# Adapter products in two groups of four, idle transposes and a new order of every engine's queue in a fused adapter and feed-forward kernel

## The chip, the cores and the metric

The kernel runs on one core of a Trainium2 chip. The metric is device time in microseconds (us) of one execution; lower is better. Five engines run their own queues in order: PE (matrix products, with PEld loading the stationary operand), DVE (vector), ACT (scalar), POOL (gpsimd) and SP, which here only issues DMAs. They meet at semaphores.

## The reference

The input x has 16 sequences ("tiles") of 128 rows by 256 columns. Each tile uses one of 8 adapters. All is float32:

```python
def cond(x, W, A, Bm, s, idx):                 # one low-rank adapter per tile
    H = einsum('btd,od->bto', x, W)
    xa = einsum('btd,brd->btr', x, A[idx])     # rank 16
    return H + einsum('btr,bor->bto', xa, Bm[idx]) * s[idx][:, None, None]

def bit_linear(x, w):                          # row-wise 8-bit x, ternary w
    xq = clip(round(x * sx), -128, 127) / sx   # sx = 127 / max(max|x| of the row, 1e-5)
    wq = clip(round(w * sw), -1, 1) / sw       # sw = 1 / max(mean|w|, 1e-5)
    return einsum('bsh,oh->bso', xq, wq)

y = cond(...)
a = bit_linear(y, w_up) * square(relu(bit_linear(y, w_gate)))   # 1024 wide
a = a * rsqrt(mean(a*a) + 1e-6) * subln_weight
out = x + bit_linear(a, w_down)
```

## The kernel before

**Tiling.** One tile is one sequence: 128 rows on the 128 partitions. The order of work is not left to a scheduler: each engine has one queue, written out by hand call by call, with the waits that it needs between the calls. Most buffers between steps exist twice (index t modulo 2). PSUM holds one gate bank pair, one up bank pair, and one bank each for y, z, o and q.

**Start stage (to about 25 us).** SP issues all loads at once: `first` (two tiles of x and the adapters' A), `second` (W, A, B), then gate, up and down weights in halves, x and the residual. PE runs 14 idle transposes of the identity (`stay_warm`, L1021), `times_a` (the two first tiles times A), and the eight adapter products `lora(n)` (L1032): A times B of adapter `lora_of[n]`, 32 rows of the array each, into the bank `lora_ps[n]`. DVE adds W to each (`add_weights`, L617) and so makes `w_eff`, one full matrix per adapter. Tiles 0 and 1 don't wait for that and use `project_early` (L1038, L1039). The weights are made ternary in these steps, for gate (n=0), up (1), down (2) and each half h: `sum_abs` (mean of the absolute values), `total` on PE (L1054), `mean` on DVE, which gives the scale `w_inv`, then `scale_weights` (times the scale, plus a constant that rounds), `round_weights` (minus the constant) and `clip`. Before the change the scaling of gate and up is POOL's (L237), the roundings are ACT's (L362) and DVE's, and the clips of gate and up DVE's (L637).

**Per tile.** `project` (PE, L1049) gives y; DVE finds its largest absolute value (`largest_y`, L594) and two small steps give `y_inv`; `round_y` (ACT, L377) rounds y to `y_q`; `turn_q1` (PE, L1089) transposes it; `keep_q1` (ACT, L365) copies it out of PSUM. `gate` and `up` (PE, L1061, L1070) are the two products, 1024 wide; ACT takes `relu_gate` (L380) and `square_relu` (L370), DVE the `product` with up (L650), ACT `sum_squares` (L383), POOL `times_norm` (L251) and `norm_root` (L254), DVE `largest_z` (L654) and small steps, POOL or, for two tiles, ACT `round_z` (L258, L388), PE `turn_q2` (L1101), ACT (10 tiles) or DVE (5) `keep_q2` (L373, L674), PE `down` (L1094), DVE `finish` (L683, adds x), SP the store. The last tile is done in two halves.

**Adapter numbers.** The number of a tile's adapter is read from SBUF into a register, on ACT in `keep_xa` and on PE in `load_adapter`. `keep_xa(t)` already reads it before its own wait for `times_a`, but the queue has a second such wait ahead of each call:

```python
act.wait_ge(s_xa, 1)
keep_xa(0)
act.wait_ge(s_xa, 2)
keep_xa(1)
...
def lora(n):
    g, e = lora_of[n] // 2, lora_of[n] % 2
    rows = slice(2 * R * g, 2 * R * (g + 1))   # 32 rows of the array, by adapter
...
lora_of = [0, 2, 4, 6, 1, 3, 5, 7]
```

So the products 0 to 3 lie in four different groups of rows, and 4 to 7 again. PE's queue before runs them as 0, 1, 2, then `project_early(0)`, 3, 4, a wait for `add_weights`, 5, `total(0)`, `project_early(1)`, 6, 7 (two of these behind waits for banks).

Of the kernel before, what the change touches and what calls it, by code (L numbers as in the profile page):

```python
# [19 lines left out]
ACT = mybir.ActivationFunctionType  # L20
ALU = mybir.AluOpType
# [14 lines left out]
def adapter_ffn(nc, x, x_rest, adapter_of, first_in, second_in, gate_wt, up_wt, down_wt, norm_w, out):  # L36
# [15 lines left out]
    with ExitStack() as ctx:  # L52
# [15 lines left out]
        def part_of(parts, t):  # L68
# [56 lines left out]
            for n in ("y_max", "y_step", "y_inv", "inv3", "sum_sq", "norm", "norm_inv", "z_max", "z_step", "z_scale",  # L125
# [14 lines left out]
        lora_ps = [gate_ps[:, 0:HALF], gate_ps[:, HALF:I], up_ps[:, 0:HALF], up_ps[:, HALF:I],  # L140
                   z_bank[:], up_ps[:, 0:HALF], up_ps[:, HALF:I], z_bank[:]]
# [77 lines left out]
        def _(pool):  # L219
# [33 lines left out]
            def norm_root(t):  # L253
                nc.gpsimd.tensor_tensor(at(norm, t)[:], at(sum_sq, t)[:], half[:], ALU.pow).then_inc(s_norm, 1)  # L254
# [22 lines left out]
            pool.wait_ge(s_sq, 1)  # L277
            norm_root(0)
            pool.wait_ge(s_prod, 2)
            times_norm(1)  # L280
            round_z(0)
            round_weights(2, 1)
            pool.wait_ge(s_sq, 2)
            norm_root(1)
# [3 lines left out]
            norm_root(2)  # L288
            times_norm(3)
            round_z(2)  # L290
            pool.wait_ge(s_sq, 4)
            norm_root(3)
            times_norm(4)
            round_z(3)
            pool.wait_ge(s_sq, 5)
            norm_root(4)
            times_norm(5)
            pool.wait_ge(s_sq, 6)
            norm_root(5)
            round_z(4)  # L300
            times_norm(6)
            round_z(5)
            pool.wait_ge(s_sq, 7)
            norm_root(6)
            times_norm(7)
            round_z(6)
            pool.wait_ge(s_sq, 8)
# [4 lines left out]
            pool.wait_ge(s_sq, 9)  # L312
            norm_root(8)
            times_norm(9)
            pool.wait_ge(s_zturn, 7)
            round_z(8)
            pool.wait_ge(s_sq, 10)
# [3 lines left out]
            pool.wait_ge(s_sq, 11)  # L321
            norm_root(10)
            times_norm(11)
            pool.wait_ge(s_zturn, 9)
            round_z(10)
            pool.wait_ge(s_sq, 12)
            norm_root(11)
            times_norm(12)
            pool.wait_ge(s_zturn, 10)
            round_z(11)  # L330
            norm_root(12)
            times_norm(13)
            pool.wait_ge(s_sq, 14)
# [3 lines left out]
            pool.wait_ge(s_sq, 15)  # L337
            norm_root(14)
            round_z(13)
# [8 lines left out]
        def _(act):  # L348
# [11 lines left out]

            def round_weights(n, h):
                nc.scalar.activation(ffn_near[n][h][:], ffn_raw[n][h][:], ACT.Identity, bias=-MAGIC).then_inc(s_rnd[n][h], 1)  # L362
# [1018 lines left out]
```

## Time and profile before

| | |
|---|---|
| median of 3 runs | 96.51 us (95.97 to 98.05) |
| profiled execution: time | 96.52 us |
| profiled execution: span, first to last instruction | 94.8 us |
| busy PE, DVE, ACT, POOL | 82.8, 80.6, 80.7, 69.6 us |
| instructions on DVE, ACT, POOL | 234, 131, 65 |

The profiled execution is as long as the median, and 1.72 us of it lie outside the span. A busy time is that of the engine's own instructions; instructions that follow each other overlap by some 0.1 us, so what an instruction costs its queue is the distance to the next one's start, which is a little less than its duration.

### The profile page before, as it was taken

To read this page: it belongs to the slowest core of one execution; us is meant where nothing else is said; L and a number is where in the kernel's file an instruction comes from. 1 tells how busy PE (TensorE), PEld (TensorE's weight loads), DVE (VectorE), ACT (ScalarE), POOL (GpSimd) and SP (SyncE) were. 2 spreads that over 40 slices of the span, in tenths; PEclk is the share of its full clock that TensorE was granted. 3 is DMA by queue.
4 is the path that set the end of the run, shared out by engine and by line. 5 is a ranking of instruction groups with operands and counts; after the bars stand their busy time and mean duration, and the time that the engine had idled before them with its cause. 6 is when DMAs were issued, how large, how long until landed. Compare 5 with 4: busy or idle time off the path is not lost.

```text
span 94.8 us, 1746 instructions
## 1 busy us (share of the span) xinstructions
PE 82.8 (87%) x550; PEld 54.9 (58%) x550; DVE 80.6 (85%) x234; ACT 80.7 (85%) x131; POOL 69.6 (73%) x65
## 2 busy tenths in 40 slices
PE   3999994997888989999998999999998979975770
PEld 3996762663453566766856554666674655644430
DVE  1018879669997999999999999999899999999950
ACT  4119797679899999999999999999999999999520
POOL 3100090805799999899999999999899999999100
PEclk9999999589999999999999999999999999999999
DMA  2999988999500000020110010101021012110311
GB/s 42 373 396 415 415 346 312 386 393 356 168 3 7 0 0 0 0 62 15 41 52 3 0 55 7 43 12 59 0 76 38 0 55 62 55 55 5 106 55 55
DMA packets 6138, 10.72 MB, mean 113 GB/s; under 512 B 498, under 2 KB 4594, under 8 KB 6002
## 3 DMA queue, kind: packets, MB, share of 16 engines
q1 hardware_dynamic: 6128, 10.62, 30.8%
q8 instruction: 4, 0.07, 0.3%
q14 instruction: 4, 0.03, 0.1%
q10 hardware_dynamic: 2, 0.00, 0.0%
HBM read 8.52 MB, written 2.10 MB: 112 GB/s over the span
## 4 chain that ended last, share of the span: by engine, by line
ACT 65%; PE 22%; DVE 8%; issue 1%; POOL 1%; POOLq 0%; DVEq 0%
ACT squares L383 17%; ACT square L370 13%; ACT relu L380 13%; ACT q_t L373 9%; ACT y_q L377 5%; ACT q_t L365 4%; PE z_ps L1021 3%; PE up_ps L1032 3%; ACT z_q L388 2%; PE y_ps L1038 2%; PE o_ps L1094 2%; PE y_ps L1049 2%; PE gate_ps L1061 2%; DVE prod L650 1%; ACT square L395 1%
## 5 line engine op out<-in xcount | busy, mean ns | idle before, releaser
L251 POOL TENSOR_TENSOR prod_g<-prod,g_all 128x1024 f32<-128x1024 f32 x15 | 35.5, 2369 | 1.0 <-DVE prod L650 0.5
L650 DVE TENSOR_TENSOR prod<-square,up_ps 128x1024 f32<-128x1024 f32 x15 | 18.2, 1215 | 0.6 <-PE up_ps L1070 0.4
L654 DVE TENSOR_REDUCE z_max<-prod_g 128x1 f32<-128x1024 f32 x15 | 18.1, 1209 | 0.0
L1049 PE MATMUL y_ps<-w_eff,x_t 128*128 x56 | 16.1, 411 | 1.2 <-ACT y_q L377 1.1
L383 ACT ACTIVATE squares<-prod 128x1026 bf16<-128x1026 f32 x15 | 16.9, 1126 | 0.2 <-DVE prod L610 0.2
L1094 PE MATMUL o_ps<-down_t,q_t 128*128 128x256 bf16 x120 | 15.6, 273 | 1.6 <-DVE o_sb L683 1.0
L380 ACT ACTIVATE relu<-gate_ps 128x1024 f32<-128x1024 f32 x15 | 16.1, 1076 | 0.9 <-PE gate_ps L1061 0.9
L1061 PE MATMUL gate_ps<-gate_t,q_t 128*128 128x512 bf16 x60 | 16.0, 391 | 0.9 <-ACT q_t L365 0.7
L370 ACT ACTIVATE square<-relu 128x1024 f32<-128x1024 f32 x15 | 16.7, 1116 | 0.0
L1070 PE MATMUL up_ps<-up_t,q_t 128*128 128x512 bf16 x60 | 15.4, 379 | 0.6 <-DVE up_t L637 0.6
L258 POOL TENSOR_SCALAR z_q<-prod_g,z_scale 128x1024 f32<-128x1024 f32 x13 | 14.8, 1135 | 0.7 <-DVE z_scale L663 0.6
L1094 PEld LDWEIGHTS o_ps<-down_t,q_t 128*128 128x128 bf16 x120 | 11.1, 98 | 5.2 <-DVE o_sb L683 1.9
L1049 PEld LDWEIGHTS y_ps<-w_eff,x_t 128*128 128x128 f32 x56 | 10.4, 199 | 4.9 <-issue 3.4
L373 ACT ACTIVATE q_t<-z_ps 128x1024 bf16<-128x1024 f16 x10 | 10.9, 1092 | 0.1
L1101 PE MATMUL z_ps<-ident_h,z_q 128*128 128x128 f16 x120 | 9.2, 219 | 1.7 <-ACT z_q L388 1.0
L377 ACT ACTIVATE y_q<-y_ps,y_inv 128x256 f32<-128x256 f32 x16 | 8.3, 520 | 2.0 <-DVE y_inv L603 2.0
L1101 PEld LDWEIGHTS z_ps<-ident_h,z_q 128*128 128x128 f16 x120 | 7.5, 98 | 4.3 <-ACT z_q L388 1.2
L1061 PEld LDWEIGHTS gate_ps<-gate_t,q_t 128*128 128x128 bf16 x60 | 5.6, 101 | 6.4 <-ACT q_t L365 1.2
L254 POOL TENSOR_TENSOR norm<-sum_sq,half 128x1 f32<-128x1 f32 x16 | 8.8, 549 | 0.2 <-DVE sum_sq L691 0.2
L1070 PEld LDWEIGHTS up_ps<-up_t,q_t 128*128 128x128 bf16 x60 | 5.5, 98 | 5.9 <-DVE up_t L637 1.0
L683 DVE SCALAR_TENSOR_TENSOR o_sb<-o_ps,o_scale,x_res 128x256 f32<-128x256 f32 x16 | 7.6, 474 | 1.3 <-PE o_ps L1115 1.1
L594 DVE TENSOR_REDUCE y_max<-y_ps 128x1 f32<-128x256 f32 x16 | 6.6, 415 | 1.8 <-PE y_ps L1049 1.7
(101 smaller groups left out, 133.4 us busy)
## 6 DMA issues: line engine op xcount, KB each, us to landing
out<-o_sb SPq DMA_DIRECT2D x16, 128.0 KB, 1.7
x_res<-in_x SPq DMA_DIRECT2D x2, 768.0 KB, 16.2
gate_raw<-in_gate_wt SPq DMA_DIRECT2D x2, 512.0 KB, 5.7
up_raw<-in_up_wt SPq DMA_DIRECT2D x2, 512.0 KB, 7.4
down_raw<-in_down_wt SPq DMA_DIRECT2D x2, 512.0 KB, 9.1
x_t<-in_x_rest SPq DMA_DIRECT2D x1, 1024.0 KB, 15.0
second<-in_second SPq DMA_DIRECT2D x1, 512.0 KB, 4.1
g_all<-in_norm_w SPq DMA_DIRECT2D x1, 512.0 KB, 10.7
```

The costliest lines, as they stand in the source:

```text
L251: nc.gpsimd.tensor_tensor(at(prod_g, t)[:], at(prod, t)[:, 0:I], g_all[:], ALU.mult).then_inc(s_pg, 1)
L370: nc.scalar.activation(at(square, t)[:], at(relu, t)[:], ACT.Square).then_inc(s_square, 1)
L373: nc.scalar.activation(at(q2_t, t)[:], z_ps, ACT.Identity, bias=-HALF_BIAS).then_inc(s_q2, 1)
L380: nc.scalar.activation(at(relu, t)[:], gate_ps[:], ACT.Relu).then_inc(s_relu, 1)
L383: nc.scalar.activation(at(squares, t)[:], at(prod, t)[:], ACT.Square, scale=SHRINK, accum_out=at(sum_sq, t)[:]).then_inc(s_sq, 1)
L650: nc.vector.tensor_tensor(at(prod, t)[:, 0:I], at(square, t)[:], up_ps[:], ALU.mult).then_inc(s_prod, 1)
L654: nc.vector.tensor_reduce(at(z_max, t)[:], at(prod_g, t)[:], AX.X, ALU.max, apply_absolute_value=True).then_inc(s_zmax, 1)
L1049: last = nc.tensor.matmul(y_ps, x_t[:, t - EARLY, k, :], w, start=(k == 0), stop=(k == KD - 1))
L1061: last = nc.tensor.matmul(gate_ps[:, cols(h)], at(q1_t, t)[:, k, :], gate_t[k][:, cols(h)], start=(k == 0), stop=(k == KD - 1))
L1070: last = nc.tensor.matmul(up_ps[:, cols(h)], at(q1_t, t)[:, k, :], up_t[k][:, cols(h)], start=(k == 0), stop=(k == KD - 1))
L1094: last = nc.tensor.matmul(o_ps, at(q2_t, t)[:, b * P:(b + 1) * P], down_t[b // (KI // 2)][:, b % (KI // 2), :], start=(b == 0), stop=(b == ...
L1101: last = nc.tensor.transpose(z_ps[:, b * P:(b + 1) * P], as_half[:, b * P:(b + 1) * P, 0], ident_h[:])
```

## The change

- The adapter products come in two groups of four (`lora_first`, `lora_second`). The four of a group have a bank each; the idle q bank is used for one.
- ACT's outer waits ahead of `keep_xa` go, so that its number is loaded before the wait. On PE `load_adapter` comes ahead of the wait for the previous tile's `y_q` for all tiles.
- 23 idle transposes are added on PE: 6 before `total(0)`, 3 before `total(1)`, 7 before `turn_q1(1)`, 3 before `project(4)`, 4 before `project(6)`.
- Work moves between engines. `keep_q1` goes from ACT to DVE for 11 tiles (all but 4, 5, 7, 10, 15) and `round_y` for 7 (0, 1, 2, 3, 4, 8, 11). `keep_q2` is now DVE's for 3 tiles (0, 8, 13) and ACT's for 12. ACT rounds z for tiles 10 and 14 (before 12 and 14). Of the weights, DVE gives up its `sum_abs`, both roundings and three clips, and has the scalings of (up, 0) and (down, 1); ACT has all six `sum_abs`, the scalings of (gate, 0) and (down, 0) and three roundings; POOL has two scalings, three roundings and four clips (both of gate, both of down).
- The queues of PE, DVE, ACT and POOL are ordered anew throughout, with the waits that the new order needs. SP's queue is as before.

Cut to its core:

```diff
-        lora_ps = [gate_ps[:, 0:HALF], gate_ps[:, HALF:I], up_ps[:, 0:HALF], up_ps[:, HALF:I],
-                   z_bank[:], up_ps[:, 0:HALF], up_ps[:, HALF:I], z_bank[:]]
+        lora_ps = [up_ps[:, 0:HALF], up_ps[:, HALF:I], gate_ps[:, 0:HALF], gate_ps[:, HALF:I],
+                   q_bank[:], z_bank[:], up_ps[:, 0:HALF], up_ps[:, HALF:I]]
...
@@ POOL
             pool.wait_ge(s_winv, 1)
             scale_weights(0, 1)
-            scale_weights(0, 0)
+            round_weights(0, 1)
+            clip(0, 1)
+            pool.wait_ge(s_rnd[0][0], 1)
+            clip(0, 0)
             pool.wait_ge(s_winv, 2)
-            scale_weights(1, 0)
             scale_weights(1, 1)
-            pool.wait_ge(s_rnd[2][0], 1)
-            clip(2, 0)
-            scale_weights(2, 1)
+            round_weights(1, 1)
+            pool.wait_ge(s_mul[2][1], 1)
+            round_weights(2, 1)
+            clip(2, 1)
             pool.wait_ge(s_prod, 1)
             times_norm(0)
...
             round_z(0)
-            round_weights(2, 1)
+            clip(2, 0)
...
@@ ACT
-            act.wait_ge(s_xa, 1)
             keep_xa(0)
-            act.wait_ge(s_xa, 2)
             keep_xa(1)
             sum_abs(0, 0)
             sum_abs(0, 1)
-            round_y(0)
             sum_abs(1, 0)
+            act.wait_ge(s_winv, 1)
+            scale_weights(0, 0)
             sum_abs(1, 1)
-            round_weights(0, 1)
-            round_y(1)
-            keep_q1(0)
+            round_weights(0, 0)
             sum_abs(2, 0)
-            keep_q1(1)
+            sum_abs(2, 1)
             relu_gate(0)
             round_weights(1, 0)
-            round_y(2)
-            round_weights(1, 1)
             square_relu(0)
             relu_gate(1)
-            round_y(3)
+            scale_weights(2, 0)
             square_relu(1)
-            keep_q1(2)
             sum_squares(0)
-            keep_q1(3)
-            round_y(4)
-            relu_gate(2)
+            round_weights(2, 0)
             sum_squares(1)
+            relu_gate(2)
             square_relu(2)
...
@@ DVE
+            def keep_q1(t):
+                nc.vector.tensor_scalar(at(q1_t, t)[:].rearrange("p k t -> p (k t)"), q_ps, HALF_BIAS, None,
+                                        ALU.subtract).then_inc(s_q1, 1)
+            def round_y(t):
+                dve.wait_ge(s_yinv, t + 1)
+                nc.vector.tensor_scalar(at(y_q, t)[:], y_ps, at(y_inv, t)[:], MAGIC_H, ALU.mult, ALU.add).then_inc(s_yq, 1)
...
             dve.wait_ge(s_tot, 1)
             mean(0)
+            round_y(0)
+            add_weights(3)
+            dve.wait_ge(s_lora, 8)
             add_weights(4)
             inverse_cube(0)
             add_weights(5)
             largest_y(1)
             add_weights(6)
             step_y(1)
+            dve.wait_ge(s_qturn, 1)
+            keep_q1(0)
             inverse_step_y(1)
-            round_weights(0, 0)
-            clip(0, 1)
-            clip(0, 0)
-            dve.wait_ge(s_tot, 2)
             mean(1)
+            round_y(1)
+            constants()
             add_weights(7)
-            sum_abs(2, 1)
+            keep_q1(1)
+            floor_column(0)
+            scale_weights(1, 0)
+            inverse_cube(1)
+            floor_column(1)
             largest_y(2)
-            step_y(2)
-            inverse_step_y(2)
             dve.wait_ge(s_tot, 3)
             mean(2)
-            scale_weights(2, 0)
-            clip(1, 0)
-            round_weights(2, 0)
-            clip(1, 1)
-            largest_y(3)
...
+            step_y(2)
+            clip(1, 1)
+            clip(1, 0)
+            scale_weights(2, 1)
+            inverse_step_y(2)
+            down_constant()
+            round_y(2)
+            dve.wait_ge(s_up, 1)
             product(0)
+            largest_y(3)
...
@@ PE
             pe.wait_ge(s_apar, 1)
-            lora(0)
-            lora(1)
-            lora(2)
+            lora_first()
             project_early(0)
-            lora(3)
-            lora(4)
-            pe.wait_ge(s_weff, 3)
-            lora(5)
+            stay_warm(o_bank, 6)
             pe.wait_ge(s_abs[0][1], 1)
             total(0)
+            pe.wait_ge(s_weff, 2)
+            lora_second()
             pe.wait_ge(s_yq, 1)
             project_early(1)
-            lora(6)
-            lora(7)
+            stay_warm(gate_ps, 3)
             total(1)
             turn_q1(0)
-            pe.wait_ge(s_q1, 1)
+            stay_warm(gate_ps, 7)
+            pe.wait_ge(s_yq, 2)
             turn_q1(1)
             pe.wait_ge(s_clip[0][0], 1)
             gate(0)
             project(2)
             total(2)
             pe.wait_ge(s_relu, 1)
             gate(1)
+            pe.wait_ge(s_clip[1][0], 1)
+            up(0)
             project(3)
-            pe.wait_ge(s_clip[1][1], 1)
-            up(0)
...
```

## Rows read from the trace of the kernel before

**Rows 1.** The page: the chain of waits by engine, share of the span.

```profile
ACT 65%; PE 22%; DVE 8%; issue 1%; POOL 1%; POOLq 0%; DVEq 0%
```

**Rows 2.** By stretch: length, busy us (instructions) of PE, PEld, DVE, ACT, POOL, clock.

```profile
14.00:25.00 11.00, 8.73 (x38) 5.25 (x37) 9.12 (x25) 8.75 (x15) 4.59 (x5) 0.84 0.98 348
25.00:85.00 60.00, 56.67 (x399) 36.17 (x398) 58.87 (x173) 59.73 (x97) 58.59 (x45) 1.00 0.09 28
```

**Rows 3.** TensorE by time to 23 us: start, duration, line, tile, idle before.

```profile
6.38 0.49 PE L1032 MATMUL gate_ps<-second,a_par 32*128 32x256 f32 x2
...
7.46 1.13 PE L1038 MATMUL y_ps<-second,first 128*128 128x256 f32 x4
...
9.74 1.13 PE L1032 MATMUL up_ps<-second,a_par 32*128 32x256 f32 x4
10.80 0.61 PE L1054 MATMUL o_ps<-abs_sum,ones 128*128 128x1 f32 x4
...
16.17 1.63 PE L1061 MATMUL gate_ps<-gate_t,q_t 128*128 128x512 bf16 x4 [0.19 <-DVE gate_t L637]
...
19.95 1.02 PE L1061 MATMUL gate_ps<-gate_t,q_t 128*128 128x512 bf16 x4
...
22.72 1.04 PE L1070 MATMUL up_ps<-up_t,q_t 128*128 128x512 bf16 x4 [0.60 <-DVE up_t L637]
```

**Rows 4.** The chain of waits in the start stage: start, us, what.

```profile
1.57 3.25 PE z_ps L1021 x14
...
8.59 0.43 PE y_ps L1039 x2
```

**Rows 5.** TensorE by stretch: start:end, length, busy us (instructions), granted clock.

```profile
14.60:16.10 1.50, 0.29 (x2) 1.00 0.90 337
16.50:19.50 3.00, 3.00 (x10) 0.50 1.07 397
```

**Rows 6.** ACT by time: the second half of gate's absolute sum.

```profile
8.64 1.04 ACT L358 ACTIVATE gate_near<-gate_raw 128x1024 bf16<-128x1024 f32 x1
```

**Rows 7.** DVE by time: start, duration, line, tile.

```profile
11.64 0.16 DVE L626 RECIPROCAL w_inv<-w_mean 128x1 f32<-128x1 f32 x1
...
20.64 0.75 DVE L629 TENSOR_SCALAR down_raw<-down_raw,w_inv 128x1024 f32<-128x1024 f32 x1
...
23.87 1.22 DVE L650 TENSOR_TENSOR prod<-square,up_ps 128x1024 f32<-128x1024 f32 x1
...
35.17 0.48 DVE L637 TENSOR_SCALAR down_t<-down_near 128x1024 bf16<-128x1024 bf16 x1
```

**Rows 8.** POOL by time: start, duration, line, tile, idle before.

```profile
11.90 2.22 POOL L237 TENSOR_SCALAR gate_raw<-gate_raw,w_inv 128x1024 f32<-128x1024 f32 x2 [7.41 <-DVE w_inv L626]
...
22.42 1.15 POOL L246 TENSOR_SCALAR down_t<-down_near 128x1024 bf16<-128x1024 bf16 x1 [3.73 <-DVE down_near L633]
...
25.17 2.36 POOL L251 TENSOR_TENSOR prod_g<-prod,g_all 128x1024 f32<-128x1024 f32 x1 [0.51 <-DVE prod L650]
...
35.35 1.28 POOL L258 TENSOR_SCALAR z_q<-prod_g,z_scale 128x1024 f32<-128x1024 f32 x1
```

**Rows 9.** Groups by line: count, busy us, mean ns of one, idle before.

```profile
L373 ACT ACTIVATE q_t<-z_ps 128x1024 bf16<-128x1024 f16 x10 | 10.9, 1092 | 0.1
...
L377 ACT ACTIVATE y_q<-y_ps,y_inv 128x256 f32<-128x256 f32 x16 | 8.3, 520 | 2.0 <-DVE y_inv L603 2.0
...
L365 ACT ACTIVATE q_t<-q_ps 128x256 bf16<-128x256 f16 x16 | 6.8, 427 | 0.0
L594 DVE TENSOR_REDUCE y_max<-y_ps 128x1 f32<-128x256 f32 x16 | 6.6, 415 | 1.8 <-PE y_ps L1049 1.7
...
L674 DVE TENSOR_SCALAR q_t<-z_ps 128x1024 bf16<-128x1024 f16 x5 | 3.4, 680 | 0.0
...
L705 DVE TENSOR_SCALAR q_t<-z_ps 128x512 bf16<-128x512 f16 x1 | 0.4, 415 | 0.0
```

**Rows 10.** Waits by pair: us in total, times, longest.

```profile
DVE prod L650 <- PE up_ps L1070: 0.4, 1, 0.4
```

More of the change, by code:

```diff
@@ L809, in _ @@
-            step_y(7)
-            inverse_norm(1)
-            inverse_step_y(7)
-            largest_z(2)
-            product(4)
-            largest_y(8)
+            inverse_step_z(1)
+            scale_out(0)
+            inverse_norm(1)
+            keep_q2(0)
+            inverse_cube(5)
+            dve.wait_ge(s_ninv, 2)
+            scale_out(1)
+            dve.wait_ge(s_up, 4)
+            product(3)
+            largest_z(2)
+            largest_y(7)
+            floor_column(4)
             dve.wait_ge(s_zmax, 3)
@@ L816, in _ @@
             step_z(2)
-            inverse_cube(7)
-            dve.wait_ge(s_zstep, 3)
-            inverse_step_z(2)
-            scale_out(1)
+            step_y(7)
+            dve.wait_ge(s_qturn, 7)
+            keep_q1(6)
+            inverse_step_y(7)
+            inverse_cube(6)
+            inverse_step_z(2)
+            product(4)
+            dve.wait_ge(s_o, 1)
+            finish(0)
+            largest_z(3)
+            largest_y(8)
+            floor_column(5)
+            inverse_norm(2)
@@ L857, in _ @@
+            largest_y(10)
             dve.wait_ge(s_zmax, 6)
             step_z(5)
-            largest_y(11)
-            floor_column(7)
-            step_y(11)
-            inverse_step_z(5)
-            inverse_step_y(11)
-            largest_z(6)
-            scale_out(3)
-            keep_q2(4)
+            step_y(10)
+            scale_out(4)
+            floor_column(7)
+            dve.wait_ge(s_up, 8)
+            keep_q1(9)
+            inverse_norm(5)
+            inverse_step_y(10)
@@ L876, in _ @@
-            product(8)
-            inverse_cube(11)
-            inverse_norm(6)
-            largest_y(12)
-            largest_z(7)
-            step_y(12)
-            scale_out(5)
-            product(9)
-            floor_column(9)
-            dve.wait_ge(s_zmax, 8)
-            step_z(7)
+            round_y(11)
+            dve.wait_ge(s_up, 9)
+            product(8)
+            dve.wait_ge(s_inv3, 10)
+            floor_column(9)
+            largest_z(7)
+            largest_y(12)
@@ L897, in _ @@
+            product(9)
+            dve.wait_ge(s_sq, 9)
+            dve.wait_ge(s_inv3, 11)
+            floor_column(10)
+            scale_out(5)
+            largest_y(13)
+            largest_z(8)
+            step_y(13)
+            scale_out(6)
             dve.wait_ge(s_zmax, 9)
             step_z(8)
+            inverse_cube(11)
+            inverse_step_y(13)
+            dve.wait_ge(s_up, 11)
+            product(10)
             dve.wait_ge(s_zstep, 9)
             inverse_step_z(8)
+            dve.wait_ge(s_o, 6)
```

596 lines of the change are left out of this document (280 added, 316 removed).

## The prediction

> **What bounds the kernel now.** I read the chain of waits first: ACT holds 65% of it [rows 1], so over most of the span the end is set by a queue and not by a wait. The table by stretch shows why: from 25 to 85 us ACT is busy 59.73 of 60 us, DVE 58.87, POOL 58.59 and PE 56.67 [rows 2]. Four queues are full at once. There, work taken from one engine is worth nothing if it is given to another that is as full: ACT has 0.27 us of air, DVE 1.13, POOL 1.41. The start stage is different. From 14 to 25 us DVE is busy 9.12 of 11 us, ACT 8.75, POOL 4.59, and the granted clock is 0.84 on average [rows 2]; there waits decide, and whatever brings the first `product` forward moves all the full queues with it. So the sum has two halves: how much earlier the full stretch begins, and what its latest queue then has more or less to do.
>
> The profiled execution lasts 96.52 us, as long as the median of the runs shown (96.51), and 1.72 us of it lie outside the span of 94.8. A measurement of this kernel can tell about 2% (1.9 us) from no change.
>
> **Adapter products and first transposes (PE).** Three products in different row groups take 7.46 - 6.38 = 1.08 us to the next start, and one by itself 10.80 - 9.74 = 1.06 [rows 3]. Width has been free up to three, so I take the fourth as free; the other bound is 1.06 us more per group, and less than one product's own time is not to be had. `project_early(0)` then ends at 8.59 + 0.43 = 9.02 [rows 4], as before. A transpose costs 3.25 / 14 = 0.232 us [rows 4]; six end at 9.02 + 1.39 = 10.4. The sum that `total(0)` needs is there at 8.64 + 1.04 = 9.7 [rows 6], so the transposes hold `total(0)` up by 0.7 us, and yet it starts 0.4 earlier than its 10.80 [rows 3], because three products no longer lie ahead of it. The scale of gate follows 1.0 us after that start (11.64 + 0.16 = 11.8 before [rows 7]): 11.4. The earlier load of the adapter number can bring ACT's sums forward, but only towards a time when the transposes run; I cost it at nothing. Without that cover it would be worth what ACT's sum now is late, some tenths.
>
> **Gate's weights (POOL, ACT).** From 11.45 POOL has four instructions in a row: scale, round, and two clips. Two scalings took 2.22 and a clip 1.15 [rows 8], so four take 4.5 and end at 16.0; ACT's own half (scale, two sums, round) lies beside that. On PE: `total(0)` and four products to 12.0, `project_early(1)` 1.5 (as 7.46 to 9.02 [rows 3, 4]), three transposes 0.7, `total(1)` 0.5, one turn, seven transposes 1.6, one turn: 16.5. `gate(0)` started at 16.17 [rows 3], so it is 0.3 later.
>
> **The clock.** From 14.6 to 16.1 us PE was busy 0.29 of 1.50 us, with the clock granted in full; from 16.5 to 19.5 the granted clock was 0.50, the lower level of 1.2 GHz [rows 5]. `gate(0)` took 1.63 us and `gate(1)`, back at 2.4 GHz, 1.02 [rows 3]. The seven transposes lie just in that idle stretch, and I take it that the clock holds. `gate(0)`, `project(2)` and `total(2)` then take 0.9 + 0.9 + 0.55 from 16.5 and end at 18.85, where before they filled 16.17 to 19.95 [rows 3]: 1.1 us gained.
>
> **Up's weights and the first product.** The down scale comes at 19.3. DVE's two clips of up wait for nothing by then and take 0.4 each (0.48 long, less overlap [rows 7]): 20.1. `up(0)` starts there instead of at 22.72 [rows 3]. Behind the clips DVE has a scaling (0.75 long [rows 7]), two small steps and `round_y(2)` at 0.33: `product(0)` at 21.3 instead of 23.87 [rows 7], **2.6 us earlier**. ACT must have its square by then: `relu_gate(0)` from 17.5, a rounding and the square at about 0.95 each end at 20.4, so it has. POOL goes on with a rounding and a clip of down once DVE has scaled (20.8), ends at 23.1, and starts `times_norm(0)` there instead of at 25.17 [rows 8]: 2.1 us earlier.
>
> **The full stretch, queue by queue.** DVE, from `product(0)` on: nine `keep_q1` more. No row shows one on DVE; the copy of 1024 took 680 ns and that of 512 took 415 [rows 9], so 256 take 282, or 0.20 after overlap. The upper bound is the 256-wide read of y in float32, 415 ns or 0.33 [rows 9]. Four `round_y` more: that same row, 0.33; lower bound 0.20. Two `keep_q2` less at 0.60, a clip of down less at 0.4, `largest_y(3)` with its small steps now behind `product(0)` for +0.5, five small steps of tiles 0 and 1 now ahead for -0.5. Sum: 1.8 + 1.3 - 1.2 - 0.4 = **+1.5 us** (bounds +1.0 to +2.7). ACT from `relu_gate(0)` on: nine `keep_q1` less at 0.3 and five `round_y` less at 0.4, two `keep_q2` more at 1.0 [rows 9], one weight instruction more at 1.0: 1.7 us less, and a start 0.3 earlier. POOL: a clip of 1.15 for a rounding of about 1.1: nothing. The seven transposes ahead of `project(4)` and `project(6)` cost PE 1.6 us; PE has 3.3 us of air [rows 2] and stands there for `y_q` anyway, so I cost them at nothing, and at most at 1.6 if that wait is gone.
>
> Ends, against before: POOL -2.1, ACT -2.0, DVE -2.6 + 1.5 = -1.1 if it keeps its 1.13 us of idle time [rows 2], -2.2 if it loses all. DVE is the latest. Its waits were for products and y from PE, some of which the new order brings forward; I take half of the air as gone: **-1.6 us**. After the last tile's halves the queues do the same as before. Span 93.2, with 1.72 outside **94.9 us**, 1.7% less.
>
> **Rivals.**
> - *The clock falls all the same.* Then the three steps from 16.5 take the 3.8 us that they took before (16.17 to 19.95 [rows 3]) and all behind them is 1.4 later: 96.3. For it: some transposes ran ahead of the idle stretch too (`turn_q1`, the 0.29 us [rows 5]) and did not help; against it: those were two. The Trainium skill, page "TensorE: Matmul & The Clock Gate", Part 4, says that transposes don't count as a busy PE for the clock in the way products do. By that rule this rival is the forecast; the trace can't decide it, since the opening transposes began at a full clock. Chance 0.2.
> - *POOL and DVE keep each other waiting.* POOL now rounds up's half at 17.1 to 18.2, just when DVE scales the other half. POOL's z rounding took 1.28 us [rows 8] while a clip of DVE's ran (35.17 to 35.65 [rows 7]); two of L237 took 2.22 or 1.11 each [rows 8]. If the later one waits for all of the other, DVE loses up to 0.6 us on the way to `product(0)`: 95.5. The Trainium skill, "SBUF — State Buffer", section "SBUF: two separate sides", has the two engines share a port pair as an exclusive lock, and the 0.17 us agree with it. Chance 0.1.
> - *DVE becomes the bound by new waits (slower).* Thirteen `keep_q1` and `round_y` now stand in DVE's queue, each `keep_q1` behind a turn on PE, with `product` and `largest_z` queued behind it, and POOL and ACT wait for those. The one wait of a product for PE cost 0.4 [rows 10]. At 0.3 each they cost 3.9 and the time is 98.8; from 0.12 each the gain is gone. Against it: most stand where PE's turn was issued well before. Chance 0.1.
> - *DVE loses all its idle time*: -2.2, 94.3. For it: POOL and ACT have that much to give. Chance 0.17.
> - *The change doesn't do what it says*: the fourth row group doesn't run beside the others, 1.06 more in each group [rows 3], the first of them straight on the scale of gate: 95.9. Chance 0.05.
>
> **How the numbers follow.** The forecast, 94.9 with its own range of 94.4 to 95.5, has 0.38. Faster by over 2% is below 94.6: the fourth rival and a quarter of the forecast, 0.27. Slower by over 2% is above 98.4: most of the third rival, 0.07. The rest, 0.66, is within 2%. The range takes in the forecast, the first, second, fourth and fifth rivals and the upper price of `keep_q1` (+1.2, 96.1): 94.0 to 97.0, which leaves out the slower rival and the rims of the others.
>
> **What would show it.** Granted clock from 16.5 to 19.5 at 1.00; `product(0)` near 21.3; `keep_q1` on DVE 0.28 long; DVE's idle time from `product(0)` on below 1.1; ACT with gaps of one to two us in the full stretch, where it had none; `times_norm(0)` near 23.1. Wrong would make it: a clock of 0.50 there, `gate(0)` much after 16.5, or DVE idle for several us with PE as releaser.

## Result and profile after

The changed kernel took **93.62 us** (median of four executions, 93.10 to 95.93) beside 96.50 us for the kernel before on the same chip: ratio **0.970, 95% interval 0.964 to 0.975**, faster by 3.0%. A second series gave 94.06 us and 0.970 (0.965 to 0.974). The forecast was 94.9 us with a range that began at 94.0: the sign came, and the size was 1.3 us short in the first series and 0.8 in the second.

Executions of one kernel differ in how long TensorE's granted clock stays at the lower level, and their mean clock falls into a few classes. The kernel before, over four later series (two executions of 137 and 446 us left out): 5 executions at a mean clock of 1.00 (median 94.82 us), 48 at about 0.98 (96.41 us), 14 at 0.964 (97.72 us); so it nearly always pays for a fall, and the class at 0.98 is 1.6 us longer than that at 1.00. Of ten executions of the changed kernel nine kept 0.99 to 1.00 (median 93.71 us) and one fell (95.93 us). In the kept traces with such a mean the only recorded fall lies in the last 1.5 us of the span (from 90.28 us in the changed kernel's), behind TensorE's work. Each ratio below is taken over the quicker executions of its series, and in two series those of the kernel before are of mixed clock (three at 1.00 and two at 0.98; two and six), so a ratio near 0.98 to 1.00 is read together with the medians.

The profiled execution of the changed kernel lasted 93.10 us, its span 91.4. TensorE by time (start, duration, line, tile), the answer to [rows 3]:

```profile
6.00 0.49 PE L1030 MATMUL up_ps<-second,a_par 32*128 32x256 f32 x2 [0.17 <-DVE a_par L583]
6.03 0.49 PE L1030 MATMUL gate_ps<-second,a_par 32*128 32x256 f32 x2
...
7.10 1.13 PE L1044 MATMUL y_ps<-second,first 128*128 128x256 f32 x4
...
8.50 0.82 PE L1019 MATMUL o_ps<-ident 128*128 128x128 f32 x6
9.35 0.61 PE L1060 MATMUL o_ps<-abs_sum,ones 128*128 128x1 f32 x4
...
13.28 0.93 PE L1019 MATMUL gate_ps<-ident 128*128 128x128 f32 x7
14.65 0.29 PE L1095 MATMUL q_ps<-ident_h,y_q 128*128 128x128 f16 x2 [0.44 <-DVE y_q L615]
15.12 0.81 PE L1067 MATMUL gate_ps<-gate_t,q_t 128*128 128x512 bf16 x3 [0.18 <-issue]
...
17.47 1.02 PE L1067 MATMUL gate_ps<-gate_t,q_t 128*128 128x512 bf16 x4
18.78 1.04 PE L1076 MATMUL up_ps<-up_t,q_t 128*128 128x512 bf16 x4 [0.29 <-DVE up_t L599]
```

Four products side by side take 7.10 - 6.00 = 1.10 us to the next start, as three did. Six idle transposes take 0.82 us, 0.14 each, and not the 0.23 of the opening ones; `total(0)` starts at 9.35, just behind them, when ACT's sum (9.11 + 0.18) is there too. Where `gate(0)`, `project(2)`, `total(2)` and `gate(1)` had run from 16.17 to 20.97 before, they now run from 15.12 to 18.49. The clock shows in the same two stretches as [rows 5]:

```profile
14.60:16.10 1.50, 1.10 (x5) 1.00 0.93 337
16.50:19.50 3.00, 2.71 (x16) 1.00 1.06 404
```

The second line's clock is 1.00 where before it was 0.50. DVE by time, against [rows 7]; the last line joins the two halves of the last tile's maximum, which I use as the end of the full stretch:

```profile
10.19 0.16 DVE L591 RECIPROCAL w_inv<-w_mean 128x1 f32<-128x1 f32 x1
...
17.97 0.75 DVE L599 TENSOR_SCALAR up_t<-up_near 128x1024 bf16<-128x1024 bf16 x2
...
19.49 0.48 DVE L615 TENSOR_SCALAR y_q<-y_ps,y_inv 128x256 f32<-128x256 f32 x1
19.89 1.21 DVE L619 TENSOR_TENSOR prod<-square,up_ps 128x1024 f32<-128x1024 f32 x1
...
84.98 0.20 DVE L665 TENSOR_SCALAR z_max<-max_half 128x1 f32<-128x1 f32 x1
```

POOL by time, against [rows 8]:

```profile
12.79 2.05 POOL L246 TENSOR_SCALAR gate_t<-gate_near 128x1024 bf16<-128x1024 bf16 x2
...
16.03 1.42 POOL L241 TENSOR_SCALAR up_near<-up_raw 128x1024 bf16<-128x1024 f32 x1
19.47 1.05 POOL L241 TENSOR_SCALAR down_near<-down_raw 128x1024 bf16<-128x1024 f32 x1 [2.02 <-DVE down_raw L594]
...
21.60 2.38 POOL L251 TENSOR_TENSOR prod_g<-prod,g_all 128x1024 f32<-128x1024 f32 x1
```

The chain of waits by engine, against [rows 1], and the table by stretch, against [rows 2]:

```profile
ACT 60%; DVE 18%; PE 10%; DMA 5%; issue 4%; SPq 0%
```

```profile
14.00:25.00 11.00, 9.25 (x47) 5.20 (x47) 10.10 (x35) 10.59 (x15) 8.82 (x8) 1.00 0.98 348
25.00:85.00 60.00, 55.57 (x405) 37.30 (x410) 59.91 (x180) 59.11 (x89) 57.85 (x45) 1.00 0.09 30
```

DVE is now busy 59.91 of 60 us, and ACT still 59.11. The full stretch is best compared from each kernel's own `product(0)` to its own join of the last tile; first the kernel before, then the changed one (length, then busy us of PE, PEld, DVE, ACT, POOL):

```profile
23.87:88.47 64.60, 59.47 (x423) 38.32 (x422) 63.44 (x181) 63.95 (x104) 62.35 (x48) 1.00 0.10 33
```

```profile
19.89:84.98 65.09, 60.13 (x428) 40.25 (x435) 64.57 (x192) 64.11 (x95) 62.88 (x49) 1.00 0.16 54
```

Two of DVE's groups are new, against [rows 9]: the rounding of y and the copies of the first transpose (count, busy us, mean ns):

```profile
L615 DVE TENSOR_SCALAR y_q<-y_ps,y_inv 128x256 f32<-128x256 f32 x7 | 3.3, 474 | 0.0
...
L610 DVE TENSOR_SCALAR q_t<-q_ps 128x256 bf16<-128x256 f16 x11 | 3.1, 280 | 0.0
```

**Where 3.4 us of the span went.** The scale of gate (`w_inv(0)`) starts at 10.19 instead of 11.64: 1.45. From there to `product(0)` it takes 19.89 - 10.19 = 9.70 instead of 12.23: 2.53. The full stretch is 65.09 - 64.60 = 0.49 longer, and what follows the join 0.09 longer. 1.45 + 2.53 - 0.49 - 0.09 = 3.40. The experiments split the 2.53. The 1.45 is not the change's alone: in the kept profiles of the changed kernel and its variants this scale starts anywhere from 10.18 to 11.26 us.

### The profile page after: what moved, and what is told of

Same layout as the page of the kernel before. It is cut to its first block, busy times and chain, and to the rows that moved or that the text cites. A ratio compares the mean times of both kernels' runs of the same rounds, so it can differ in the third digit from the quotient of the medians.

```text
span 91.4 us, 1790 instructions
## 1 busy us (share of the span) xinstructions
PE 80.1 (88%) x565; PEld 54.9 (60%) x573; DVE 80.2 (88%) x245; ACT 80.1 (88%) x119; POOL 71.4 (78%) x67
## 4 chain that ended last, share of the span: by engine, by line
ACT 60%; DVE 18%; PE 10%; DMA 5%; issue 4%; SPq 0%
ACT squares L391 15%; ACT square L376 12%; ACT relu L388 12%; ACT q_t L380 11%; DMA second<-in_second 5%; DVE w_eff L586 5%; ACT y_q L384 4%; PE y_ps L1055 4%; DVE y_q L615 2%; ACT z_q L396 2%; DVE y_max L563 2%; PE o_ps L1100 2%; DVE z_max L623 1%; ACT q_t L371 1%; PE up_ps L1030 1%
## 5 line engine op out<-in xcount | busy, mean ns | idle before, releaser
L1055 PE MATMUL y_ps<-w_eff,x_t 128*128 x56 | 15.4, 398 | 1.0 <-DVE y_q L615 0.6
L1067 PE MATMUL gate_ps<-gate_t,q_t 128*128 128x512 bf16 x55 | 14.5, 379 | 0.4 <-issue 0.2
L1100 PEld LDWEIGHTS o_ps<-down_t,q_t 128*128 128x128 bf16 x120 | 11.4, 98 | 5.0 <-DVE o_sb L650 1.2
L380 ACT ACTIVATE q_t<-z_ps 128x1024 bf16<-128x1024 f16 x12 | 13.0, 1080 | 0.2 <-PE z_ps L1108 0.2
L1055 PEld LDWEIGHTS y_ps<-w_eff,x_t 128*128 128x128 f32 x56 | 9.6, 189 | 4.2 <-issue 3.1
L1019 PE MATMUL z_ps<-ident 128*128 128x128 f32 x21 | 4.3, 374 | 1.6 <-POOL ident L222 1.6
```

The source lines that it names most:

```text
L380: nc.scalar.activation(at(q2_t, t)[:], z_ps, ACT.Identity, bias=-HALF_BIAS).then_inc(s_q2, 1)
L1055: last = nc.tensor.matmul(y_ps, x_t[:, t - EARLY, k, :], w, start=(k == 0), stop=(k == KD - 1))
L1067: last = nc.tensor.matmul(gate_ps[:, cols(h)], at(q1_t, t)[:, k, :], gate_t[k][:, cols(h)], start=(k == 0), stop=(k == KD - 1))
L1100: last = nc.tensor.matmul(o_ps, at(q2_t, t)[:, b * P:(b + 1) * P], down_t[b // (KI // 2)][:, b % (KI // 2), :], start=(b == 0), stop=(b == ...
```

## Experiments

| Kernel | Median, us (range; executions) | Mean clock | Ratio to the kernel before |
|---|---|---|---|
| changed kernel, first series | 93.62 (93.10 to 95.93; 4) | 0.99 to 1.00, one 0.977 | 0.970 (0.964 to 0.975) |
| changed kernel again | 94.06 (92.88 to 94.49; 6) | 0.991 to 1.00 | 0.970 (0.965 to 0.974) |
| changed, no idle transposes | 94.31 (93.36 to 96.08; 11) | two 1.00, nine 0.963 to 0.982 | 0.992 (0.986 to 0.997) |
| before + seven transposes | 95.29 (94.94 to 95.75; 10) | all 0.999 to 1.00 | 0.999 (0.993 to 1.004) |
| before + seven + groups of four | 95.08 (94.49 to 96.78; 12) | ten 0.99 to 1.00, two 0.975 | 0.993 (0.989 to 0.998) |
| changed, waits for the adapter number as before | 93.74 (92.81 to 94.10; 4) | 0.992 to 1.00 | 0.986 (0.969 to 1.002) |
| changed, longer runs of transposes | 94.19 (93.24 to 94.88; 4) | 0.994 to 1.00 | 0.990 (0.959 to 1.021) |
| changed, ten transposes of 23 | 93.63 (92.88 to 96.20; 7) | four 0.99 to 1.00, three 0.98 | 0.978 (0.966 to 0.990) |
| changed, without the seven late ones | 93.79 (93.59 to 94.06; 6) | 0.996 to 1.00 | 0.981 (0.974 to 0.987) |
| changed, without the first six | 93.52 (92.78 to 93.87; 6) | 0.998 to 1.00 | 0.971 (0.967 to 0.974) |
| changed + 15 reductions on DVE | 95.95 (95.00 to 96.63; 10) | 0.991 to 1.00 | 0.995 (0.991 to 0.998) |
| changed + 15 copies on ACT | 96.29 (95.49 to 97.43; 9) | 0.992 to 1.00 | 0.999 (0.995 to 1.002) |
| changed + 15 fills on POOL | 94.35 (93.91 to 95.15; 4) | 0.994 to 1.00 | 0.980 (0.974 to 0.986) |

For what the clock is worth I compare medians of one series, and for all else kernels of the same clock. Medians of the kernel before differ by up to 0.45 us between series (96.51, 96.42, 96.06, 96.42, without the two long executions), so differences of some tenths across series prove nothing.

### Does the change repeat?

The changed kernel itself.

> The changed kernel once more, for more executions beside the next three and for how often its clock falls. If the transposes settle the clock: a mean granted clock of 0.99 to 1.00 in at least 9 of 10 executions, time 93.1 to 93.8. If the clock's fall is only shifted to another place: a third or more of the executions near 0.98 and above 95.

94.06 us, above the 93.1 to 93.8 that were expected; ratio 0.970 as before, and no execution of the six fell. The profiled execution lasted 94.29 us with a span of 91.8: against the first one 0.4 us more span, and 0.8 us more outside it. The span's share is in the start: the transposes ahead of `total(0)` began at 9.19 instead of 8.50, and from `w_inv(0)` on it is about the same again, 9.56 us to `product(0)` (10.89 to 20.45) and 65.08 us of full stretch.

The traces show what differed. A trace's record of the granted clock begins some microseconds after the first instruction, in every kept trace with the full clock; ahead of it there is no record, and the profile prints 1.00. It begins at 4.94 us in the changed kernel's first profile and at 7.02 in the repeat, at 6.23 in the kernel before and at 4.30 in the kernel before with seven transposes (below). In the six traces where it begins among TensorE's 128-wide products and transposes of the opening, these start 0.213 us apart up to there and 0.111 behind it, about half, as between the two levels of the clock. TensorE's opening, first the kernel before, then the one with seven transposes:

```profile
4.61 1.06 PE L1025 MATMUL q_ps<-first 128*128 128x128 f32 x4
```

```profile
1.57 3.06 PE L1021 MATMUL z_ps<-ident 128*128 128x128 f32 x14 [1.57 <-POOL ident L222]
4.46 0.61 PE L1025 MATMUL q_ps<-first 128*128 128x128 f32 x4
```

By these distances the opening ran at the lower level, for a time that differs from one execution to the next.

### The clock, from both sides

All 23 transposes are taken out:

```diff
-            stay_warm(o_bank, 6)
...
-            stay_warm(gate_ps, 3)
...
-            stay_warm(gate_ps, 7)
...
-            stay_warm(z_bank, 3)
...
-            stay_warm(z_bank, 4)
```

> The changed kernel without any of the 23 added transposes. If they keep the clock up: a granted clock of 0.50 over some us from gate(0) on, gate(0) 1.6 us long instead of 1.0, first product 1 to 2 us later than 19.9, time 94.5 to 95.5. If they don't count for the clock, or it holds anyway in the new order: total(0) not earlier than ACT's sum at 9.3, first product within 0.2 of 19.9, time 93.2 to 93.6.

And the seven between the first two turns alone are put into the kernel before:

```diff
             turn_q1(0)
+            stay_warm(gate_ps, 7)
```

> The kernel before with one edit: seven idle transposes between turn_q1(0) and turn_q1(1), where PE stood idle. If they keep the clock up: granted clock 1.00 from 16.5 to 19.5, gate(0) 1.0 long, first product 1.2 to 1.4 us earlier than 23.87, time 95.1 to 95.4. If transposes don't count for the clock: 0.50 there as before, time 96.5.

Without any, nine of eleven executions fell. TensorE of one that fell for long, by time and by stretch (clock in the column after the busy time):

```profile
15.73 0.29 PE L1095 MATMUL q_ps<-ident_h,y_q 128*128 128x128 f16 x2 [1.20 <-DVE y_q L615]
...
17.05 2.07 PE L1055 MATMUL y_ps<-w_eff,x_t 128*128 x4
18.91 0.85 PE L1060 MATMUL o_ps<-abs_sum,ones 128*128 128x1 f32 x4
19.63 1.87 PE L1067 MATMUL gate_ps<-gate_t,q_t 128*128 128x512 bf16 x4
21.29 1.91 PE L1076 MATMUL up_ps<-up_t,q_t 128*128 128x512 bf16 x4
```

```profile
17.00:20.00 3.00, 3.00 (x10) 0.50 1.07 426
20.00:23.00 3.00, 3.00 (x9) 0.50 1.05 352
```

A projection of 2.07 us is one of 1.13 at the lower level, and `w_inv(0)` to `product(0)` takes 11.98 us here instead of 9.70. With seven transposes in the kernel before, its clock held in ten executions of ten, against 5 of 67 without them:

```profile
13.93 0.94 PE L1021 MATMUL gate_ps<-ident 128*128 128x128 f32 x7
15.23 0.29 PE L1089 MATMUL q_ps<-ident_h,y_q 128*128 128x128 f16 x2 [0.37 <-ACT q_t L365]
15.94 0.81 PE L1061 MATMUL gate_ps<-gate_t,q_t 128*128 128x512 bf16 x3 [0.42 <-DVE gate_t L637]
...
21.13 1.04 PE L1070 MATMUL up_ps<-up_t,q_t 128*128 128x512 bf16 x4 [0.60 <-DVE up_t L637]
```

```profile
16.50:19.50 3.00, 2.80 (x15) 1.00 1.06 411
```

What follows: in the kernel before the seven transposes alone keep the clock, and in the changed kernel the 23 together do (nine of ten, against two of eleven); seven alone were not tried there. In the kernel before it is worth 96.51 - 95.29 = 1.2 us by medians of the same series. In the profiles it is 12.23 - 11.10 = 1.13 us between `w_inv(0)` and `product(0)` (11.18 to 22.28). So of the 2.53 us, 1.13 are the clock. The five executions of the kernel before that kept the clock by themselves took 94.82 us, 0.5 less than 95.29; whether the seven transposes cost that or those executions were quick for another reason, no kept trace shows.

What a fall costs the changed kernel is not settled. Without transposes, seven executions at 0.975 to 0.982 took 93.76 to 94.53 us, and two at 1.00 took 93.36 and 93.72; but the changed kernel's own fall took 95.93 us beside a median of 93.71, and with ten transposes (below) three falls took 95.03 to 96.20.

The other 1.40 us lie almost wholly in one place. From the scale of down (the third `w_inv`) to `product(0)` it takes 3.43 us in the kernel before (20.44 to 23.87), 3.43 with the seven transposes (18.85 to 22.28) and 3.43 with the groups of four as well (19.55 to 22.98); in every kept profile of the changed order with the clock held it takes 2.05 or 2.06 (17.84 to 19.89 in the first). In both orders `up(0)` waits there for DVE's last clip of up. With the seven transposes, DVE and ACT by time:

```profile
18.85 0.16 DVE L626 RECIPROCAL w_inv<-w_mean 128x1 f32<-128x1 f32 x1
19.05 0.75 DVE L629 TENSOR_SCALAR down_raw<-down_raw,w_inv 128x1024 f32<-128x1024 f32 x1
19.72 0.42 DVE L637 TENSOR_SCALAR up_t<-up_near 128x1024 bf16<-128x1024 bf16 x1
20.05 0.69 DVE L633 TENSOR_SCALAR down_near<-down_raw 128x1024 bf16<-128x1024 f32 x1
20.66 0.42 DVE L637 TENSOR_SCALAR up_t<-up_near 128x1024 bf16<-128x1024 bf16 x1
```

```profile
19.17 1.05 ACT L362 ACTIVATE up_near<-up_raw 128x1024 bf16<-128x1024 f32 x1
```

DVE scales and rounds a half of down ahead of the last clip, which ends at 21.08, 2.23 us after the scale of down starts; and ACT, which rounds both halves of up there, has the second one ready only at 20.22. In the changed kernel POOL rounds one half of up (16.03 to 17.45) and ACT the other, DVE's two clips come first and end at 18.72, 0.88 us after that scale, the scaling of down stands behind them, and no rounding of down is DVE's. From the last clip's end to `product(0)` it is 1.2 us in both. No run moved this part alone: the size is what is left between kernels of the same clock, and the cause is read from these rows.

### Groups of four alone, clock held

The kernel before with the seven transposes and the eight products in two groups of four:

```diff
-        lora_ps = [gate_ps[:, 0:HALF], gate_ps[:, HALF:I], up_ps[:, 0:HALF], up_ps[:, HALF:I],
-                   z_bank[:], up_ps[:, 0:HALF], up_ps[:, HALF:I], z_bank[:]]
+        lora_ps = [up_ps[:, 0:HALF], up_ps[:, HALF:I], gate_ps[:, 0:HALF], gate_ps[:, HALF:I],
+                   q_bank[:], z_bank[:], up_ps[:, 0:HALF], up_ps[:, HALF:I]]
...
             lora(2)
+            lora(3)
             pe.wait_ge(s_xak, 1)
             pe.wait_ge(s_second, 16)
             project_early(0)
-            lora(3)
+            pe.wait_ge(s_abs[0][1], 1)
+            pe.wait_ge(s_ones, 1)
+            total(0)
...
             turn_q1(0)
+            stay_warm(gate_ps, 7)
```

> The kernel before with two parts of the change and no other: the seven idle transposes between the first two turns, and the adapter products in two groups of four, so that the sum of gate's magnitudes is taken on TensorE ahead of the second group instead of behind three single products. The kernel before with the seven transposes alone took 95.29 us as median of ten executions, with the clock granted in full in all of them. Theory (start): the groups bring that sum 0.7 us forward (9.7 instead of 10.34), and with it the scale of gate and all behind it: 94.5 to 94.8 us, first product near 21.7. Rival (order): the groups are hidden behind another wait (gate's weights that land late, or POOL's scaling), and what lies between 95.29 and the changed kernel's 93.6 to 94.1 comes from the new split of the weight work between POOL and ACT: 95.2 to 95.4, first product near 22.3. Rival (row groups): the fourth product of a group takes its own 1.06 us: 95.5 or more.

95.08 us, and 94.96 over the ten executions whose clock held, where 95.29 was without the groups, in another series. These 0.2 to 0.3 us are less than the 0.45 by which the kernel before differs between the two series, so no gain is shown. The fourth product is free here too (7.55 - 6.45 = 1.10 us). Two of these twelve executions fell, with the seven transposes in place. Why the groups bring so little shows on TensorE and ACT:

```profile
8.52 0.59 PE L1039 MATMUL y_ps<-second,xa_sb 128*128 128x256 f32 x2
10.55 0.60 PE L1054 MATMUL o_ps<-abs_sum,ones 128*128 128x1 f32 x4 [1.44 <-ACT gate_near L358]
```

```profile
8.09 1.06 ACT L358 ACTIVATE gate_near<-gate_raw 128x1024 bf16<-128x1024 f32 x1 [0.39 <-DMA gate_raw<-in_gate_wt]
```

TensorE is ready for `total(0)` at 9.1 and stands 1.44 us for ACT's two sums. The first began at 8.09, when its weights had landed, and the second ended at 10.50. The scale of gate starts at 11.39, not earlier than the 11.18 without the groups. The rank of `total(0)` in TensorE's queue is not what sets it in this execution: ACT's sums are, and under them the transfer.

### The adapter number

Both outer waits for `times_a` are put back ahead of `keep_xa`, so that the adapter number is loaded behind the wait:

```diff
+            act.wait_ge(s_xa, 1)
             keep_xa(0)
+            act.wait_ge(s_xa, 2)
             keep_xa(1)
```

> The changed kernel with ACT's two outer waits ahead of keep_xa put back, so that the adapter number is loaded after the wait. If the earlier load is on the path, as the changed trace has total(0) start just when ACT's sum is there: keep_xa 0.6 to 0.9 later, ACT's second sum ends 0.4 to 0.6 later, total(0) and all behind it as much, time 94.0 to 94.2. If it is hidden, as the prediction had it: time 93.55 as with the change.

93.74 us, not to be told from the changed kernel (93.62 and 94.06). In its profile the two copies do come 0.9 us later than in the first profile (6.65 and 7.33 us instead of 5.76 and 6.44) and `total(0)` starts at 10.15. The repeat is the closer comparison, as its clock record begins at the same time (7.02 and 7.00 us): copies at 5.80 and 6.66, `total(0)` at 9.85, `w_inv(0)` at 10.89 beside 10.99 here, `product(0)` at 20.45 beside 20.69. So the edit may cost 0.1 to 0.2 us, which is less than executions of one kernel differ by.

### The other transposes

Longer runs (10, 5 and 12 instead of 6, 3 and 7 in the start); ten of the 23 (without the six, three and four); without the three and four of the full stretch; without the first six alone:

```diff
-            stay_warm(o_bank, 6)
+            stay_warm(o_bank, 10)
```

> The changed kernel with 10, 5 and 12 idle transposes in place of 6, 3 and 7 in the start stage, so that at the 0.14 us each that its trace shows they take as long as the prediction priced the 6, 3 and 7 at 0.232. If the start stage sets the end and the price of the transposes was the error: total(0) 0.55 us later, gate(0) 0.8 to 1.1 later, first product near 20.9, time 94.2 to 94.7 against some 93.55 for the changed kernel. If the gain beyond the forecast came from the full stretch instead: first product as much later, but the end within 0.3 of 93.55.

```diff
-            stay_warm(o_bank, 6)
...
-            stay_warm(z_bank, 3)
...
-            stay_warm(z_bank, 4)
```

> The changed kernel without the six transposes ahead of gate's sum and without the three and four ahead of the fifth and seventh projection; ten of the 23 stay (three ahead of the second sum, seven between the first turns). Theory (six in the way): the six end 0.8 us after the first projection, and gate's sum stands behind them; without them it starts when ACT's sum is there, 0.2 to 0.7 us earlier: 93.2 to 93.8 us against 94.06 and 93.62 for the changed kernel in its two series. Rival (landing): in most executions ACT's sum waits for gate's weights to land, later than the six end; then nothing moves: 93.6 to 94.1. Rival (clock): fewer transposes let the granted clock fall once in most executions, as it did in nine of eleven executions without any: 0.97 to 0.98 and 94.3 to 94.5.

```diff
-            stay_warm(z_bank, 3)
...
-            stay_warm(z_bank, 4)
```

> The changed kernel without the seven transposes in two groups ahead of the fifth and seventh projection, early in the full stretch; the other sixteen stay. The forecast costed them at nothing, since TensorE stands there for y. Theory (free, and idle in effect): no difference, 93.6 to 94.1, clock as with them. Rival (TensorE's queue): they cost up to their 0.9 us, since the first tiles are short of TensorE: 92.8 to 93.3. Rival (clock): without them the granted clock falls there, and the time rises by 0.5 or more: 94.3 to 95.3, clock 0.98.

```diff
-            stay_warm(o_bank, 6)
```

> The changed kernel without the six transposes ahead of gate's sum; the other seventeen stay. With ten left the time was 92.88 to 93.63 us in four executions at a clock of 0.99 to 1.00, and 95.03 to 96.20 in three at 0.98; without the seven ahead of the fifth and seventh projection alone all six executions stayed at 1.00. Theory (the six guard the clock): without them the granted clock falls in some executions again, about three in seven, and these are near 95.5; the others are near 93.3, half a microsecond faster than the changed kernel's 93.6 to 94.06. Rival (the six only cost): all executions at 0.99 to 1.00 and 93.0 to 93.5. Rival (landing): gate's weights land later than the six end, and the time is that of the changed kernel, 93.6 to 94.1, whatever the clock.

The late seven do nothing: without them 93.79 us, six executions of six at 0.996 to 1.00. The first six do nothing that can be measured either: 93.52 us without them, all at 0.998 to 1.00, which speaks against their guarding the clock. TensorE without them, by time:

```profile
8.68 0.59 PE L1045 MATMUL y_ps<-second,xa_sb 128*128 128x256 f32 x2
9.60 0.61 PE L1060 MATMUL o_ps<-abs_sum,ones 128*128 128x1 f32 x4 [0.33 <-ACT gate_near L360]
```

In this execution the gap is there without the six too, as a wait for ACT. In the repeat of the changed kernel they did hold `total(0)` up: ACT's sum was there at 9.1, and TensorE came to `total(0)` at 9.85. With both sets gone, three executions of seven fell (0.978 to 0.982) and took 95.03 to 96.20 us, though each set alone could go. Seven executions are too few to say whether that is the sets or chance, and this stays open. Longer runs gave 94.19 us, where 94.2 to 94.7 was expected and the changed kernel took 93.62 and 94.06: unclear. Their profile does repeat the price: ten transposes take 1.09 us to the next start (8.77 to 9.86), 0.11 each. None of these kernels beats the changed one by more than its spread; the one without the first six is the best median (93.52), and equal to it within error.

### Which queue bounds the full stretch

Fifteen instructions that nothing needs are added to one queue, one a tile for the first fifteen, which puts all or all but one of them into the full stretch: 128-wide reductions on DVE (279 ns), copies on ACT (383 ns), fills on POOL (208 ns).

```diff
+                nc.vector.tensor_reduce(pad[:, t, 0:1], ident[:], AX.X, ALU.max)
```

> The changed kernel with one idle 128-wide reduction behind each of DVE's 15 products, some 0.20 us of its queue each, 3.0 in all. If DVE alone sets the pace of the full stretch, as the prediction had it: 2.5 to 3.0 us longer, 96.0 to 96.6. If ACT sets it and DVE has room: under 1.5 longer, below 95.

```diff
+                nc.scalar.activation(pad[:, t, :], ident[:], ACT.Identity)
```

> The changed kernel with one idle 128-wide copy behind each of ACT's 15 squares, some 0.27 us of its queue each, 4.0 in all. If DVE alone sets the pace and ACT has the 0.9 us of room that the prediction's sum gave it: about 3 us longer, 96.5. If ACT is bound as tightly as DVE: 3.7 to 4.0 longer, 97.2 to 97.6. If ACT had two us and more of room: below 95.6.

```diff
+                nc.gpsimd.memset(pad[:, t, :], 0.0)
```

> The changed kernel with one idle 128-wide memset behind each of POOL's 15 products with the norm weights, some 0.15 to 0.20 us of its queue each, 2.2 to 3.0 in all. If POOL has the 1.0 us of room that the prediction's sum gave it: 1.2 to 2.0 us longer, 94.8 to 95.6. If all three queues are bound alike: 2.2 to 3.0 longer, 95.8 to 96.6.

The full stretch of each, from its `product(0)` to its join (length, busy us of PE, PEld, DVE, ACT, POOL), first the changed kernel in the same series, then with DVE's, ACT's and POOL's additions:

```profile
20.45:85.53 65.08, 60.12 (x428) 40.21 (x435) 64.57 (x192) 64.22 (x96) 62.86 (x49) 1.00 0.15 51
```

```profile
20.56:87.78 67.22, 60.71 (x428) 39.95 (x435) 67.12 (x208) 64.85 (x96) 62.95 (x49) 1.00 0.15 49
```

```profile
19.95:87.33 67.38, 61.05 (x428) 39.88 (x435) 64.98 (x193) 66.91 (x110) 62.83 (x49) 1.00 0.15 51
```

```profile
20.70:86.66 65.96, 60.12 (x428) 40.18 (x435) 64.72 (x193) 64.36 (x96) 64.96 (x64) 1.00 0.15 49
```

DVE's busy time rises by 67.12 - 64.57 = 2.55 us and the stretch by 2.14: 0.84 us for each. ACT's rises by 2.69 and the stretch by 2.30: 0.86. POOL's rises by 2.10 and the stretch by 0.88: 0.42. DVE and ACT bound it together, and POOL has about a microsecond of room. By medians the additions cost 1.9, 2.2 and 0.3 us beside the 94.06 of the same series, POOL's less than either of its expectations.

## Why the prediction was wrong in size

**Right.** Groups of four cost nothing more (1.10 us beside 1.08). The clock from 16.5 to 19.5 is 1.00, and the first rival, a fall all the same, came in one execution of ten. That the transposes do it is shown for the seven in the kernel before, and in the changed kernel for the 23 together. By the Trainium skill, "TensorE: Matmul & The Clock Gate", Part 4, transposes don't count as a busy PE; the measurement decides against it here, ten executions of ten at 1.00 with seven of them and 5 of 67 without. The profile of that kernel says the same of the opening: when its clock record began with the full clock, at 4.30 us, TensorE had run nothing but idle transposes. So the prediction's reason for leaving this undecided, that the opening transposes "began at a full clock", was a misreading of a column that has no record there. The copy of the first transpose on DVE was priced at 282 ns and measured 280. DVE's idle time in the full stretch was to fall from 1.13 to about 0.57 us, and fell from 1.16 to 65.09 - 64.57 = 0.52. ACT was to have 1.7 us less to do from `relu_gate(0)` on, and up to the join was busy 68.02 us instead of 69.40, 1.38 less. The early adapter number was costed at nothing, and nothing could be measured.

**The step that failed** is the price of an idle transpose: "a transpose costs 3.25 / 14 = 0.232 us". The row was of the opening, where fourteen take 3.25 us in the changed kernel too, at the lower clock by the distances shown above. Later ones, the same operation on the same operand, take 0.82 us for six and 0.93 for seven, about 0.14 each by the same measure, and 0.11 from one start to the next. The term entered twice:
- *Ahead of `total(0)`.* The six were to hold it until 1.39 us after `project_early(0)`, 10.4. In the two profiles `project_early(0)` ended at 8.66 and 9.35 (forecast 9.02) and `total(0)` started at 9.35 and 9.85, 0.69 and 0.50 later. `w_inv(0)` was to start at 11.24 (its end at 11.4) and starts at 10.19 and 10.89. Of the first difference 0.36 us is the execution's own, from the earlier rise of its clock; in the repeat that rise was late, and the scale still came 0.35 us early.
- *Ahead of `gate(0)`.* With three and seven at 0.232, TensorE was to be ready at 16.5, half a microsecond after POOL's clips. At the true price POOL's clips end it (12.79 + 2.05 = 14.84) together with the second tile's y, and `gate(0)` starts at 15.12, 4.77 us after the end of `w_inv(0)` instead of 5.1. From `gate(0)` to `product(0)` 4.8 us were forecast and 4.77 measured.

The second mis-sized term is **DVE's work in the full stretch**: forecast +1.5 us (bounds +1.0 to +2.7), measured 64.57 - 63.44 = +1.13. The stretch grew by 0.49 instead of 0.95.

For the repeat, the three differences are 0.35 at the scale, 0.50 from there to `product(0)` and 0.47 in the stretch: 1.3 us, from a forecast span of 93.2 to one of 91.9, and 91.8 was measured. (Its time of 94.29 us has 2.5 outside the span, where the forecast put 1.72.)

**A claim that was half right:** "DVE is the latest". DVE is at its limit (0.84), but ACT is as much so (0.86). ACT was to show gaps of one to two microseconds in the full stretch; it stands idle for 65.09 - 64.11 = 0.98 us there in all, where it was 0.65 before.

**The other rivals.** *POOL and DVE keep each other waiting*: it happens, at the place named, and costs POOL and not DVE. POOL's rounding of up from 16.03 took 1.42 us instead of 1.05; DVE's scaling had begun at 15.80, and 16.03 + 1.42 - 1.05 = 16.40 is about when it was over. The Trainium skill, "SBUF — State Buffer", section "SBUF: two separate sides", has whichever of a GpSimd instruction and a DVE instruction of certain kinds starts first hold a shared port pair to its end, with the other blocked; this row agrees. `product(0)` did not pay, as POOL's rounding was over at 17.45 and DVE's clips began at 17.97. *New waits on DVE*: its idle time fell, so they cost nothing that shows. *DVE loses all its idle time*: 0.64 of 1.16 us went, so no. *The fourth row group*: refuted.

**How the gain divides**, by the profiles: 1.45 us up to the scale of gate, 1.13 the clock, 1.40 the new order ahead of `product(0)`, less 0.49 in the full stretch. The first term is 0.75 in the repeat and moves with each execution's clock rise and with the landing of gate's weights, for which ACT waited 1.27 us in the profile without the late transposes (`w_inv(0)` at 11.16); how much of it is the change's stays open. Of the groups of four by themselves no gain is shown.

## What to carry to other kernels

Price an added instruction from a row of the same clock: the opening of this kernel gave 1.7 times the price that the same transposes had some microseconds later, though the profile prints 1.00 for both. Where a fall of the clock lies on the path, try filling TensorE's gap ahead of it, and look at many executions, since the fall comes in most and not in all. Where three queues are full, look for the gain in the start: there, what stood in a queue ahead of the one step that others wait for was worth, by subtraction, as much as the clock.

## What was not expected of the hardware

- The granted clock of the opening reads 1.00 in the profile of both kernels, yet transposes there stand 0.213 us apart and later ones 0.111. The trace has no clock record there: it begins 4.3 to 7.3 us after the first instruction in the fourteen kept traces, and where it begins the distance halves.
- The clock's fall is nearly certain in one kernel (62 of 67), rare in another (1 of 10), and comes in classes: mean clocks of 0.98 and of 0.964 in the kernel before, 1.3 us apart.
- At a full clock the changed kernel still spreads over 1.6 us (92.88 to 94.49). Two profiled executions differ by 0.4 us in the span, which arises ahead of `w_inv(0)` with a clock that rose at 4.94 in one and 7.02 us in the other, and by 0.8 us outside the span, which no row explains.
